# An audio tower on one core: attention and GRU written anew

### What does this kernel compute?

```python
h = tok_layernorm(patches @ W + b) * gamma + beta            # eps 1e-3
xn = layernorm(h)                                           # eps 1e-5
cq = layernorm(xn @ W_dq, q_ln_g, q_ln_b)
q = concat(cq @ W_uq, rope(cq @ W_qr))                      # 8 heads of 16 + 2
ckv = layernorm(xn @ W_dkv, kv_ln_g, kv_ln_b)
K, V = split(ckv @ W_ukv); k = concat(K, rope(xn @ W_kr))
h = h + (softmax(mask(q k^T * scale)) @ V) @ W_o.T
x = layernorm(h)
for t in range(10):
    z = sigmoid(x_t @ Wuz.T + buz + hid @ Wwz.T + bwz)
    r = sigmoid(x_t @ Wur.T + bur + hid @ Wwr.T + bwr)
    c = tanh(x_t @ Wu.T + bu + (hid * r) @ Ww.T + bw)
    hid = z * hid + (1 - z) * c
out = h + sigmoid(hids @ Wo.T + bo)
```

### Which lines change?

Layernorm means are taken out of the weights once (the tokeniser's, the two down projections', the output projection's), so that the norm before the down projections needs no pass of its own: the down projection reads the transposed `h1`, and the statistics of `h1` enter the later scale. The rotation of the queries is multiplied into ten small weights; that of the keys is a product on TensorE with a constant. Gate biases are added to the GRU's input weights, with 1 added to its input. Queries stay in PSUM and all query-key products run on VectorE; the softmax is divided by its sum before it weighs the values; GpSimd weighs the values in parts of two to four keys, and TensorE adds the keys up by matmuls against the identity, which also transposes. The gates `tr`, `tz` and `keep` stay in PSUM. Four orders, one for each engine, replace the single one, and of the products of zeros only five at the start are left. The groups of the front stay as they were. Cut to its core:

```diff
-KEEP = (2, { ("x_turn", 0): 3, ("proj", 0): 2, ...
-FILL = (7, 1, 0, 5, 0, 2, 0, 0, 0)
+KEYS = [[(0, 2)], [(0, 4)], [(0, 3), (3, 6)], [(0, 4), (4, 8)], [(0, 3), (3, 6), (6, 10)]]
+VALUES = [[(0, 2)], [(0, 2), (2, 4)], [(0, 3), (3, 6)], [(0, 4), (4, 8)], [(0, 4), (4, 7), (7, 10)]]
+PE_ORDER = [
...
+    ("r", 5, 1), ("z", 5), ("h2", 3), ("c", 5, 0), ("c", 5, 1), ("mix", 4, 0), ("mix", 4, 1), ("mix", 4, 2),
+    ("h2", 4), ("xg_turn", 3), ("out", 1), ("r_x", 3), ("z_x", 3), ("r", 6, 0), ("r", 6, 1), ("z", 6), ("xg_turn", 4),
...
+WARM = 5
@@ gpsimd
+                if stage == "weigh":
+                    lo, hi = VALUES[j][part[0]]
+                    pool.wait_ge(s_v, j + 1)
+                    pool.wait_ge(s_pn, j + 1)
+                    weights = pn[:, j, lo:hi, :].rearrange("p s h -> p (s h)").unsqueeze(2) \
+                        .broadcast_to([128, (hi - lo) * HEADS, DH])
+                    nc.gpsimd.tensor_tensor(prod_v[:, j, lo:hi, :, :].rearrange("p s h d -> p (s h) d"),
+                                            v[:, lo:hi, :].rearrange("p s (h d) -> p (s h) d", h=HEADS), weights,
+                                            ALU.mult).then_inc(s_prod_v, 1)
@@ scalar
-                        nc.scalar.activation(tr[:, m, :], r_cols(m, t), ACT.Tanh, scale=0.5,
-                                             bias=half_bias[:, m:m + 1]).then_inc(s_tr[m], 1)
+                    nc.scalar.activation(cols(r_ps[m], j), cols(r_ps[m], j), ACT.Tanh, scale=0.5) \
+                        .then_inc(s_tr[m], 1)
+                    nc.scalar.activation(z_both(j), z_both(j), ACT.Tanh, scale=0.5).then_inc(s_tz, 1)
@@ vector
+                    nc.vector.tensor_reduce(tok_sum[:, :], source, AX_X, ALU.add).then_inc(s_prep_sum, 1)
+                    dve.wait_ge(s_prep_sum, 1)
+                    centred(w_tok[:, :, :], source, tok_sum[:, :].unsqueeze(2).broadcast_to([128, 2, D]), D) \
+                        .then_inc(s_tok_w, 1)
+                    queries = mm_ps[:, 0:HEADS * HD].unsqueeze(1).broadcast_to([128, hi - lo, HEADS * HD])
+                    nc.vector.tensor_tensor(prod[:, j, lo:hi, :, :].rearrange("p s h d -> p s (h d)"), k[:, lo:hi, :],
+                                            queries, ALU.mult).then_inc(s_prod, 1)
-                    nc.vector.tensor_reduce(mixed[:, half],
-                                            prod_v[:, 0:S, :, :].rearrange("p s h d -> p (h d) s")[:, half, :], AX_X,
-                                            ALU.add).then_inc(s_mixed, 1)
+                    nc.vector.tensor_tensor(pn[:, j, 0:S, :], p[:, j, 0:S, :],
+                                            rden[:, j, :].unsqueeze(1).broadcast_to([128, S, HEADS]), ALU.mult) \
+                        .then_inc(s_pn, 1)
+                    nc.vector.scalar_tensor_tensor(out=rh[:, m, :], in0=cols(r_ps[m], j), scalar=1.0,
+                                                   in1=hs[:, m, j - 1, :], op0=ALU.add, op1=ALU.mult) \
+                        .then_inc(s_rh[m], 1)
+                    nc.vector.scalar_tensor_tensor(out=keep_both, in0=z_both(j), scalar=1.0, in1=hs[:, :, j - 1, :],
+                                                   op0=ALU.add, op1=ALU.mult).then_inc(s_keep, 1)
@@ tensor
-                    for _ in range(FILL[t]):
-                        nc.tensor.matmul(r_ps[0][:, 2 * B:6 * B], zeros[:, 0:128], zeros[:, 0:4 * B],
-                                         start=False, stop=False, skip_group_check=True)
+                if stage == "mix":
+                    lo, hi = VALUES[j][part[0]]
+                    if lo == 0:
+                        wait_for(turn_free)
+                    pe.wait_ge(*((s_prod_v, value_parts(j, part[0] + 1)) if j else (s_prod_v0, 1)))
+                    for s in range(lo, hi):
+                        mm = nc.tensor.matmul(turn_ps[:, 0:D], prod_v[:, j, s, :, :].rearrange("p h d -> p (h d)"),
+                                              ident[:, :], start=(s == 0), stop=(s == 2 * j + 1))
+                    if hi == 2 * j + 2:
+                        mm.then_inc(s_onT_ps, 1)
+                if stage == "lat":
+                    for i in range(a, b):
+                        mm = nc.tensor.matmul(y_ps[:, (i - a) * LAT:(i - a + 1) * LAT], h1T[:, i, :], w_d[:, :],
+                                              start=True, stop=True)
```

More of the change, by code:

```diff
@@ L34 @@
 EPS_TOK, EPS = 1e-3, 1e-5
+LQ, LKV, LKR = 0, DKV, 2 * DKV
+LAT = 2 * DKV + QR
+KVR = DKV + QR
 TOKW = 0
-WDOWN = TOKW + 2 * D
-WKR = WDOWN + DQ + DKV
-WOUT = WKR + HEADS * R
+WD = TOKW + 2 * D
+WOUT = WD + LAT
 PACK_A = WOUT + D
+WQR = D
+WQS = WQR + QR
+GQ = WQS + QR
+PACK_Q = GQ + 2
+WROT = 2 * D
+GKV = WROT + T * QR
+PACK_KV = GKV + 2
 WX = 0
@@ L45 @@
 WO = WH + 3 * KC * H
-BIAS_X = WO + KC * D
-BIAS_H = BIAS_X + 3 * KC
-PACK_G = BIAS_H + 3 * KC
+PACK_G = WO + KC * D
 RG, ZG, CG = range(3)
-UPQ = D + HEADS * R + 2 * HEADS * R
-ROT = UPQ - D
-LATENT = DQ + DKV
 GROUPS = [[0], [1, 2], [3, 4]]
[L56 to L67, removed]
@@ L74 @@
[L74 to L103, removed]
-]
@@ L106 @@
[L106 to L111, removed]
-FILL = (7, 1, 0, 5, 0, 2, 0, 0, 0)
-def audio_tower(nc, x, pack_a, pack_q, pack_kv, rows, pack_g, rope, out):
+XF = 2 * len(GROUPS[0]) + 1
@@ L117, in audio_tower @@
+WARM = 5
+def audio_tower(nc, x, pack_a, pack_q, pack_kv, rows, bias_rows, pack_g, rope, out):
     with ExitStack() as ctx:
@@ L192, in audio_tower @@
         mm_ps = bank("mm_ps")
-        kv_ps = bank("kv_ps")
-        r_ps = [bank(f"r_ps{m}") for m in range(KC)]
+        y_ps = bank("y_ps")
+        r_ps = [bank(f"r{m}_ps") for m in range(KC)]
         z_ps = bank("z_ps")
-        c_ps = [bank(f"c_ps{m}") for m in range(KC)]
+        c_ps = [bank(f"c{m}_ps") for m in range(KC)]
         s_x_first = sem("s_x_first")
@@ L211, in audio_tower @@
         s_ident = sem("s_ident")
+        s_centre = sem("s_centre")
+        s_shift = sem("s_shift")
+        s_prep_sum = sem("s_prep_sum")
+        s_tok_w = sem("s_tok_w")
+        s_lat_ps = sem("s_lat_ps")
+        s_lat_sum = sem("s_lat_sum")
+        s_lat_w = sem("s_lat_w")
+        s_out_sum = sem("s_out_sum")
+        s_out_mean = sem("s_out_mean")
+        s_out_w = sem("s_out_w")
+        s_rope_parts = sem("s_rope_parts")
+        s_rope_w = sem("s_rope_w")
+        s_wx_ps = sem("s_wx_ps")
+        s_wx = sem("s_wx")
         s_scaled = sem("s_scaled")
-        s_hbias = sem("s_hbias")
         s_xT_ps = sem("s_xT_ps")
@@ L292, in w_o, with cols @@
             return w_hs[:, at:at + D]
-        def r_cols(m, t):
-            return r_ps[m][:, (t % 2) * B:(t % 2 + 1) * B]
+        def cols(ps, t):
+            return ps[:, (t % 2) * B:(t % 2 + 1) * B]
         def z_cols(m, t):
-            return z_ps[:, (2 * m + t % 2) * B:(2 * m + t % 2 + 1) * B]
-        def c_cols(m, t):
-            return c_ps[m][:, (t % 2) * B:(t % 2 + 1) * B]
-        def parts_done(j):
-            return sum(len(parts(i)) for i in range(j))
-        def tiles_done(g):
-            return GROUPS[g][-1] + 1
@@ new lines, in z_both, with keep_cols, span, group_of @@
+        def z_both(t):
+            return z_ps[:, 0:4 * B].rearrange("p (m e b) -> p m e b", m=KC, e=2)[:, :, t % 2, :]
+        def keep_cols(m):
+            return z_ps[:, (4 + m) * B:(5 + m) * B]
+        keep_both = z_ps[:, 4 * B:6 * B].rearrange("p (m b) -> p m b", m=KC)
+        def span(g):
+            return GROUPS[g][0], GROUPS[g][-1] + 1
+        def group_of(j):
+            return [g for g, tiles in enumerate(GROUPS) if j in tiles][0]
+        def key_parts(j, part=0):
+            return sum(len(KEYS[i]) for i in range(j)) + part
@@ L372, in _, with value_parts, steps_stored @@
+        def value_parts(j, part=0):
+            return sum(len(VALUES[i]) for i in range(1, j)) + part
+        def steps_stored(t):
+            return t + 1
         @block.sync
         def _(sp):
-            sp.dma_start(x_sb[:, 0:3 * D], x[:, 0:3 * D]).then_inc(s_x_first, 16)
-            sp.dma_start(x_sb[:, 3 * D:], x[:, 3 * D:(T + 1) * D]).then_inc(s_x, 16)
+            sp.dma_start(x_sb[:, 0:XF * D], x[:, 0:XF * D]).then_inc(s_x_first, 16)
+            sp.dma_start(x_sb[:, XF * D:], x[:, XF * D:(T + 1) * D]).then_inc(s_x, 16)
@@ L415, in _ @@
[L415 to L425 removed]
+            pool.wait_ge(s_ident, 1)
@@ new lines, in _ @@
+            nc.gpsimd.tensor_scalar(centre[:, 0:D], ident[:, :], 1.0, -1.0 / D, ALU.mult, ALU.add) \
+                .then_inc(s_centre, 1)
+            pool.wait_ge(s_gamma, 16)
+            nc.gpsimd.tensor_scalar(shift_b[:, :], gamma_b[:, D:2 * D], 1.0, 0.5, ALU.mult, ALU.add) \
+                .then_inc(s_shift, 1)
+            pool.wait_ge(s_shift, 1)
+            for stage, j, *part in POOL_ORDER:
+                if stage == "rstd_tok":
+                    a, b = span(j)
+                    pool.wait_ge(s_mv_tok, b)
```

(229 more changed lines are left out.)

879 lines of the change are left out of this document (345 added, 534 removed), and 25 rows, old and new, of tables (ACT_ORDER, DVE_ORDER, PE_ORDER).

### Where does the old version spend its time?

How to read it: one execution, slowest core, us unless ns; L and a number is a source line. 1 busy time by engine, 2 the same in 40 slices (tenths; PEclk the granted TensorE clock), 3 DMA queues, 4 the chain that set the end, 5 groups by cost and what they waited for, 6 DMA issues and landing times.

```text
span 90.4 us, 2178 instructions
## 1 busy us (share of the span) xinstructions
PE 75.1 (83%) x790; PEld 54.7 (61%) x792; DVE 59.4 (66%) x222; ACT 37.0 (41%) x130; POOL 32.0 (35%) x59
## 2 busy tenths in 40 slices
PE   4996887999998979399999998379997649799950
PEld 1364435864484747287875895179755637698730
DVE  1026429879658866682879867999959996435530
ACT  4302104540475392537963224321563244635620
POOL 3002474425747591338097319500048002000000
PEclk9999999999999999999965556965999999999999
DMA  1899400000000000000000010000000010001100
GB/s 39 212 283 373 182 0 0 0 0 4 0 7 0 0 0 0 0 11 0 0 0 11 0 29 0 0 4 0 7 0 0 0 36 0 0 15 22 29 15 15
DMA packets 1862, 2.92 MB, mean 32 GB/s; under 512 B 294, under 2 KB 1660, under 8 KB 1724
## 3 DMA queue, kind: packets, MB, share of 16 engines
q1 hardware_dynamic: 1706, 2.66, 9.9%
q10 hardware_dynamic: 146, 0.13, 0.6%
HBM read 2.46 MB, written 0.33 MB: 31 GB/s over the span
## 4 chain that ended last, share of the span: by engine, by line
PE 40%; DVE 25%; issue 12%; POOL 11%; ACT 8%; POOLq 1%; DVEq 0%
PE c_ps L752 6%; PE kv_ps L839 6%; DVE mixed L667 5%; DVE stats L574 4%; POOL rstd L412 4%; PE mm_ps L937 3%; PE mm_ps L784 3%; PE r_ps L741 3%; PE c_ps L741 3%; DVE prod L357 3%; POOL rstd L446 3%; PE mm_ps L789 2%; PE mm_ps L931 2%; DVE mv L578 2%; PE kv_ps L853 2%
## 5 line engine op out<-in xcount | busy, mean ns | idle before, releaser
L752 PE MATMUL c_ps<-zeros 128*128 128x512 bf16 x41 | 12.2, 421 | 1.3 <-DVE zeros L568 1.2
L741 PE MATMUL r_ps<-hs,w_hs 128*64 128x64 f32 x144 | 7.2, 247 | 2.7 <-DVE hs L719 2.7
L741 PEld LDWEIGHTS r_ps<-hs,w_hs 128*64 128x64 f32 x144 | 5.9, 153 | 4.0 <-DVE hs L719 3.1
L667 DVE TENSOR_REDUCE mixed<-prod_v 128x64 f32<-128x128 f32 (+4 forms) x10 | 7.7, 790 | 0.7 <-POOL prod_v L368 0.7
L408 POOL TENSOR_SCALAR ve<-mv 128x2 f32<-128x2 f32 (+2 forms) x9 | 1.9, 210 | 17.3 <-DVE mv L578 17.3
L443 POOL TENSOR_SCALAR ve<-mv 128x1 f32<-128x1 f32 x5 | 1.4, 272 | 18.6 <-DVE mv L578 18.6
L543 ACT ACTIVATE tr<-r_ps,half_bias 128x64 f32<-128x64 f32 x18 | 4.7, 313 | 7.8 <-PE r_ps L741 7.8
L368 POOL TENSOR_TENSOR prod_v<-v,p 128x512 f32<-128x512 f32 (+3 forms) x4 | 6.9, 1715 | 2.4 <-ACT p L526 2.4
L741 PE MATMUL c_ps<-rh,w_hs 128*64 128x64 f32 x144 | 7.0, 248 | 0.5 <-DVE rh L699 0.3
L752 PEld LDWEIGHTS c_ps<-zeros 128*128 128x128 bf16 x43 | 4.1, 104 | 5.0 <-DVE zeros L568 1.2
L357 POOL TENSOR_TENSOR prod<-k,q 128x288 f32<-128x288 f32 (+1 forms) x6 | 6.4, 1070 | 2.0 <-DVE sc L640 1.9
(11 more groups left out here) (113 smaller groups left out, 158.6 us busy)
## 6 DMA issues: line engine op xcount, KB each, us to landing
w_g<-pack_g SPq DMA_DIRECT2D x1, 1286.0 KB, 7.1
out<-o SPq DMA_DIRECT2D x10, 32.0 KB, 1.8
x_sb<-x SPq DMA_DIRECT2D x1, 256.0 KB, 4.2
cs<-rope SPq DMA_DIRECT2D x1, 240.0 KB, 4.2
w_a<-pack_a SPq DMA_DIRECT2D x1, 146.5 KB, 4.0
w_a<-pack_a ACTq DMA_DIRECT2D x1, 128.0 KB, 2.3
gamma_b<-rows SPq DMA_DIRECT2D x1, 128.0 KB, 3.8
x_sb<-x SPq DMA_DIRECT2D x1, 96.0 KB, 2.7
```

Of the source, the lines that this page charges most:

```text
L667: nc.vector.tensor_reduce(mixed[:, half], prod_v[:, 0:S, :, :].rearrange("p s h d -> p (h d) s")[:, half, :], AX_X, ALU.add).then_inc(s_mi ...
L741: mm = nc.tensor.matmul(dst[c * 64:(c + 1) * 64, :], weights[:, c * 64:(c + 1) * 64], moving, start=start, stop=stop, skip_group_check=True)
L752: nc.tensor.matmul(c_ps[1][:, :], zeros[:, 0:128], zeros[:, :], start=True, stop=True)
```

### How long did it take before?

| what | value |
|---|---|
| time, median of 2 runs | 94.93 us (93.47 to 96.39) |
| the profiled execution's own time | 92.19 us |
| its span | 90.4 us |
| busy: TensorE / VectorE / ScalarE / GpSimd | 75.1 / 59.4 / 37.0 / 32.0 us |
| chain that ended last: TensorE / VectorE / issue / GpSimd / ScalarE | 40 / 25 / 12 / 11 / 8% |
| tile 0's attention output and its norm input ready (`xg` ends) | 26.9 us |
| tile 4's attention output projected (`kv_ps` L853 ends) | 75.6 us |
| granted TensorE clock, mean of the span | 0.923 |

### What did the forecast say?

It took VectorE's attention work between GRU steps to bound 27 to 75.6 us, then a serial chain. About 9 us in the middle, 2 in front, less 0 to 2 at the end: 10 to 11 of 94.9, so 84 us, range 76 to 93.

### Faster or slower?

New time over old: 1.0709, so slower.

| what | before | after |
|---|---|---|
| time, median | 95.18 us (10 runs) | 99.53 us (11 runs) |
| ratio, 95% interval | | 1.0709 [1.0635, 1.0784] |
| span of the profiled execution | 90.4 us | 97.9 us |
| busy: TensorE / VectorE / ScalarE / GpSimd | 75.1 / 59.4 / 37.0 / 32.0 us | 82.4 / 43.9 / 28.7 / 25.5 us |
| tile 0's norm input (`xg`) ends at | 26.9 us | 51.0 us |

The change made the kernel 7% slower. Some executions of either kernel are some per cent slower than the rest: the table's medians are of all of them, while the ratios and, from here on, the times of whole kernels are means of the rest (92.8 us before, 99.4 after).

What follows compares the result with a forecast made beforehand.

Steps and rivals of the forecast that it cites:

- about 7 us of key sums: Middle stretch, TensorE: it gains the sums over keys, 30 matmuls at some 0.24 us, about 7 us.
- 12.2 us and more of zeros: Middle stretch, TensorE: products of zeros, 12.2 us and more, go where the sums over keys come in.
- 2 us less in the first 27 us: Front: norm leaves tile 0's chain (1.7 us), rotation and query copies too (about 1); centring adds some 0.7.
- The prediction's rival: Without zeros the clock halves in front and GRU, gates cost about 0.4 us more, PSUM banks serialise: 98 us; slower 0.10.
- The terms that held: Middle: sums over keys, 7.7 us, leave VectorE; shorter GpSimd products and `keep` in PSUM give some 4 us back.
- its sum: Whole kernel: front, middle and end together save about 10 to 11 us of 94.9, giving 84 us.
- 9 in the middle: From 27 us to 75.6 us, attention work on VectorE between GRU steps: about 9 us saved.
- 0 to 2 at the end: End: four GRU steps instead of three follow the last attention tile, with some overlap: 0 to 2 us lost.
- VectorE's smaller product: Middle: VectorE takes GpSimd's products, undisturbed 0.42 us for one size and 0.61 for the other, 3.1 us added.

### Why was the prediction wrong?

**The main cause.** The change took out the products of zeros with which the kernel before kept TensorE at its full rate in the front, and without them TensorE ran the first 51 us at half rate. The kernel before with nothing but those products removed became 11.0% slower (102.6 us against 92.4). The changed kernel with zeros put back, nine of them at the start, and its order kept, fell from 99.4 to 91.2 us, 1.8% faster than the kernel before instead of 7.1% slower.

**The step that failed.** The prediction booked the zeros as work that goes away: TensorE would gain about 7 us of key sums "where its 12.2 us and more of zeros go". They were no load to be saved but what held the clock up. From that it took every matmul of the new front at the old durations and expected 2 us less in the first 27 us. Instead the four projection matmuls took 1.22 us where they had taken 0.71, and tile 0's input to the GRU came at 51.0 us instead of 26.9. Not all of these 24.1 us are the rate's: in the traced executions the zeros, nine of them at the start, took 9.1 of them back (41.9 us), and zeros and moved stages together 14.3 (36.7 us).

**The other side was named, with the right time and too small a chance.** The prediction's rival was just this, half rate in the front and the GRU, at 98 us, and slower had a chance of 0.10; measured were 99.4 us. Half of the rival did not come: TensorE rose at 51.3 us, behind eight products of key sums (1.92 us without a gap) and the transposes after them, and the GRU's first products, at 53.7 us, took 0.66 us for eight, which is the full rate. So no step of the GRU ran at half rate, and the loss lies in the front; that the two times are so close is partly luck.

**The terms that held, and a sum that agrees by luck.** VectorE's busy time fell from 59.4 to 43.9 us. `keep` took 0.28 us while GpSimd multiplied, where one had taken 2.09 us. The products of queries and keys, all on VectorE, took 5.6 us. With zeros put into the front and the users of the late weights and of the rotary constants moved behind work that does not need them, the changed kernel took 85.2 us; the prediction had said 84. That does not confirm its sum. It had the front 2 us shorter and the rest some 7 to 9 us shorter (9 in the middle, less 0 to 2 at the end, so 9 to 11 us in all and not 10 to 11; one price in it, 0.42 us for VectorE's smaller product, is 0.45 in the trace, which moves the sum by 0.1). In this kernel the front is 9.8 us longer and the rest 16.9 us shorter: two misses that cancel.

**A term that was missing.** The new order lets TensorE prepare the GRU's input weights, and GpSimd scale the hidden ones, before the second group's front. Those weights landed at 18.5 us, 6.8 us later than before (issued at 4.6 and landing 7.1 us later there; issued at 7.6 and landing 10.9 us later here). At full rate this costs 3.9 us (91.2 against 87.4 with these stages moved back, where the zeros that fill the wait are left out as well); without zeros, moving them back took the kernel from 99.4 to 97.0 us in one execution and to between 99.2 and 100.3 in three others. Why the weights land later was not tested; the issue of the rotary constants ahead of them took 3.22 us on the queue, 0.35 before.

**A term that was sized too small.** From the end of tile 4's attention output the tail grew from 14.9 to 17.8 us, 2.9 us where 0 to 2 were forecast for a fourth GRU step behind it.

**What stays open.** Which work of the front raises TensorE's rate, and when, was not found. Even with both, the zeros and the moved stages, tile 0's input comes at 36.7 us, 9.8 us later than before. The new order puts tile 1's attention and the last group's down projections ahead of it, and the part behind is shorter by 16.9 us; which of this is moved work and which is saved was not separated. Nor was it tested how much of that comes from TensorE staying at full rate there, where in the kernel before its granted clock fell to 0.50 from 48 to 53 us.

### What carries over to other kernels?

Before taking out work that nobody waits for, ask what else it does: products of zeros in idle time can be what keeps TensorE at its full rate, and a front of small dependent matmuls pays for their removal in each of them. Compare one matmul of the same shape early and late in the trace before believing a clock row. Here the wait for the late weights showed its full price, 3.9 us, only once the engine was fast, so repair the rate first and measure the order then. Zeros that fill a wait are work too: a block sized for the full rate ran some 3 us past the landing of the weights in an execution whose rate was still half ahead of it.

### What did the runs show of the hardware that was not expected?

The profile's granted clock reads 1.00 in stretches where matmuls ran at half rate. In the changed kernel it is 1.00 from the start, while eight like matmuls took 1.92 us at 48.5 us and twelve took 1.60 us at 59.9; the two rates are those of the engine's two levels, 1.2 and 2.4 GHz. In all these runs the rate was half at the start, and the row reads 1.00 there too. The Trainium skill (TensorE: Matmul & The Clock Gate, section "Seeing it yourself") warns that clock events in traces are not always reliable; this trace agrees.

A stretch of float32 matmuls with hardly a gap did not raise the rate. In the changed kernel TensorE was busy 8.4 of the 8.5 us from 18.5 to 27.0 us, and its next matmuls still took twice their time (the 186-column down projections of two tiles 1.59 us, against 0.88 in the run with zeros and the moved stages). Yet float32 work did stand alone ahead of the rise elsewhere: at 51.3 us in the changed kernel, and at about 42 us in the kernel before without its zeros, where eight like matmuls took 1.12 us at 38.3 and 0.66 at 42.5. With zeros in bf16 the rate was full within the first 7 us in the kernel before and in one run of the changed kernel, which had five of them at the start and two after the first transposes, and in two that had nine and two; in another run, with the same products up to there, it was still half at 10 us. So these runs show that the zeros matter and not which work raises the rate. The Trainium skill (TensorE: Matmul & The Clock Gate, section "What's actually happening") says that the array is throttled by default and that activity releases it. Full rate with the zeros and half without them agrees with it; 8.4 us of float32 work that did not release it does not fit it as it stands there. The same section puts the ramp's price under 1% of a typical kernel's span. Here, without the zeros, the rate rose only at about 42 us in the kernel before, and it was 11.0% slower.
